# Seam between cross attention and self attention: a second PSUM bank for one transpose, one copy later, one group of products earlier

### What does this kernel compute?

```python
x = x + L0_xattn(layernorm(x), ctx_1024, mask, ...)   # 16 heads of 8 dims, 257 keys
x = x + L0_attn(layernorm(x), ...)                    # causal self attention, 32 keys
x = x + L0_ffn(layernorm(x), ...)
x = x + L1_xattn(layernorm(x), ctx_1024, ...)
x = x + L1_attn(layernorm(x), ...)
x = x + L1_ffn(layernorm(x), ...)

# _L0_xattn_ref, per sequence and head
scores = q @ k.T / sqrt(8) + (1 - mask) * -10000.0
z = softmax(scores) @ v                # then z @ wo.T + bo
# _L0_attn_ref, per sequence and head
scores = where(causal, q @ k.T / sqrt(8), -10000.0)
ctx = softmax(scores) @ v              # then ctx @ Wo + bo
```

### What was edited?

The turn of the second half of cross attention's last sequence goes to `scores[0]`, a bank whose last scores have been read, in place of `turned`, and waits for those reads (`maxed`) and not for the copy of the half before it (`p_copied`). Self attention's copy stage moves from 10 to 11, and that of its first group alone to 12 (tick 35, behind cross attention's last copy, where it was tick 33, ahead of the last two). Self attention's value products move from stage 17 to 16: for the first group that is tick 39, ahead of cross attention's last output product at tick 40; for the fourth group it is tick 63, ahead of the first group's output product of the same tick. Self attention's first scores also wait for cross attention's last turned copy.

```diff
     "sa": dict(
-        RSTD=1, NORMED=4, TURN=11, COPY=10, PRODUCT=13, SPLIT=16, BLOCK=16, SCORE=19, BOUND=21, MAXIMUM=23,
+        RSTD=1, NORMED=4, TURN=11, COPY=11, PRODUCT=13, SPLIT=16, BLOCK=16, SCORE=19, BOUND=21, MAXIMUM=23,
...
-        UPDATE=42, V_PRODUCT=17, VALUE=23, BIAS=36, INNER=23),
+        UPDATE=42, V_PRODUCT=16, VALUE=23, BIAS=36, INNER=23),
...
-    def group(self, stage):
+    def group(self, stage, first=None):
+
+        if first is not None and self.tick == self.timing.tick(0, first):
+            return Group(0)
         after = self.tick - self.timing.tick(0, stage)
-        return Group(self.timing.groups.index(after)) if after in self.timing.groups else None
+        if after not in self.timing.groups or (first is not None and after == self.timing.groups[0]):
+            return None
+        return Group(self.timing.groups.index(after))
...
+    def turn_bank(s, part):
+
+        return scores[0] if s == B - 1 and part == 1 else turned
...
             pe.wait_ge(exped, 2 * s + part + 1)
-            if 2 * s + part > 0:
+            bank = turn_bank(s, part)
+            if bank is not turned:
+                pe.wait_ge(maxed, B * NHG)
+            elif 2 * s + part > 0:
                 pe.wait_ge(p_copied, 2 * s + part)
...
-                    mm = nc.tensor.transpose(turned[:, at:at + P], probs[s % 2][:, 2 * part + i, c * P:(c + 1) * P],
+                    mm = nc.tensor.transpose(bank[:, at:at + P], probs[s % 2][:, 2 * part + i, c * P:(c + 1) * P],
...
-                                 turned, ACT.Copy).then_inc(p_copied, 1)
+                                 turn_bank(s, part), ACT.Copy).then_inc(p_copied, 1)
...
+FIRST_COPY = 12
...
-        g = step.group(COPY)
+        g = step.group(COPY, first=None if windowed else FIRST_COPY)
...
-            xa_end.update({"score": [end["scores"]], "qk": [end["key"]], "v": [end["turned"]], "pt": [end["z"]],
+            xa_end.update({"score": [end["scores"], end["turned"]], "qk": [end["key"]], "v": [end["turned"]], "pt": [end["z"]],
```

### What does the profiler show before the change?

How to read it: one execution, slowest core, us unless ns; L and a number is a source line. 1 busy time by engine, 2 the same in 40 slices (tenths; PEclk the granted TensorE clock), 3 DMA queues, 4 the chain that set the end, 5 groups by cost and what they waited for, 6 DMA issues and landing times.

```text
span 174.0 us, 5119 instructions; the slowest of 8 cores (169.6 to 174.0 us)
## 1 busy us (share of the span) xinstructions
PE 148.5 (85%) x1768; PEld 115.5 (66%) x1768; DVE 129.3 (74%) x511; ACT 109.8 (63%) x341; POOL 59.7 (34%) x112
## 2 busy tenths in 40 slices
PE   0768799999999999859768888989999688889993
PEld 0436568766876776647556656669988577669992
DVE  1446937796888788377779899999777756479894
ACT  0073469988898998716776456557697474584540
POOL 1226436072775040223003532246650565520000
PEclk9999999999999999996999999999999999999999
DMA  5699999999500000000000000000000000000011
GB/s 119 123 254 204 157 283 364 301 218 270 205 14 0 6 0 0 4 2 4 4 2 4 0 2 4 0 2 4 4 0 4 0 4 0 4 0 4 0 30 30
DMA packets 5368, 11.43 MB, mean 66 GB/s; under 512 B 608, under 2 KB 3552, under 8 KB 5216
## 3 DMA queue, kind: packets, MB, share of 16 engines
q1 hardware_dynamic: 4336, 10.33, 22.4%
q10 hardware_dynamic: 1008, 0.79, 1.9%
HBM read 10.86 MB, written 0.26 MB: 64 GB/s over the span
## 4 chain that ended last, share of the span: by engine, by line
PE 58%; DVE 16%; ACT 8%; issue 6%; DMA 6%; POOL 2%; SPq 1%; DVEq 0%; POOLq 0%; ACTq 0%
PE all_banks L411 9%; DMA all_x<-in_x_dram 6%; PE all_banks L508 5%; PE all_banks L523 5%; PE all_banks L1823 5%; PE all_banks L859 4%; PE all_banks L425 4%; PE all_banks L1837 4%; PE all_banks L490 4%; PE all_banks L848 3%; PE all_banks L875 2%; PE all_banks L883 2%; PE all_banks L1567 1%; ACT gelu_hidden L1585 1%; PE all_banks L931 1%
## 5 line engine op out<-in xcount | busy, mean ns | idle before, releaser
L553 ACT ACTIVATE xa_probs<-xa_masked,xa_neg_max 128x257 f32<-128x257 f32 x64 | 31.9, 502 | 0.1
L570 DVE CUSTOM_DVE_ANT_0 xa_masked<-all_banks,xa_mask 128x257 f32<-128x257 f32 x64 | 24.4, 420 | 7.9 <-PE all_banks L523 7.9
L542 ACT ACTIVATE xa_probs_t<-all_banks 128x512 f32<-128x512 f32 x32 | 18.9, 591 | 11.9 <-PE all_banks L411 11.2
L411 PE MATMUL all_banks<-all_constants,xa_probs 128*128 128x128 f32 x128 | 21.6, 294 | 1.1 <-ACT xa_probs_t L542 1.0
L411 PEld LDWEIGHTS all_banks<-all_constants,xa_probs 128*128 128x128 f32 x128 | 15.1, 150 | 5.2 <-issue 4.4
L425 PE MATMUL all_banks<-all_keys_t,all_matrices 128*128 128x257 f32 x32 | 12.5, 480 | 5.1 <-DMA all_keys_t<-in_ctx_t_dram 4.5
L523 PE MATMUL all_banks<-xa_k_t,xa_q_blocks 32*128 32x257 f32 x128 | 13.0, 479 | 1.9 <-DVE xa_neg_max L570 1.4
L1823 PE MATMUL all_banks<-late_x_t,all_matrices 128*128 128x256 f32 x40 | 11.9, 388 | 0.5 <-ACT moe_gate L1852 0.5
L387 POOL TENSOR_TENSOR xa_own_inv<-xa_inv_den,all_constants 128x512 f32<-128x512 f32 x4 | 4.2, 1047 | 23.7 <-DVE xa_inv_den L708 23.7
L553 ACT ACTIVATION_READ_ACCUMULATOR xa_probs<-xa_masked,xa_neg_max 128x1 f32 x64 | 12.3, 192 | 0.0
L490 PEld LDWEIGHTS all_banks<-all_matrices,xa_ctx_diff 128*128 128x128 f32 x64 | 10.0, 201 | 1.5 <-issue 0.5
(11 more groups left out here) (243 smaller groups left out, 376.1 us busy)
## 6 DMA issues: line engine op xcount, KB each, us to landing
all_matrices<-in_matrices_dram SPq DMA_DIRECT2D x1, 2756.5 KB, 20.7
all_keys<-in_ctx_rows_dram SPq DMA_DIRECT2D x4, 512.0 KB, 18.6
all_keys_t<-in_ctx_t_dram SPq DMA_DIRECT2D x3, 514.0 KB, 12.4
xa_mask<-in_mask_dram SPq DMA_DIRECT2D x3, 514.0 KB, 15.3
all_keys_t<-in_ctx_t_dram ACTq DMA_DIRECT2D x4, 128.5 KB, 8.2
all_rows<-in_rows_dram SPq DMA_DIRECT2D x1, 384.5 KB, 14.4
xa_mask<-in_mask_dram SPq DMA_DIRECT2D x2, 128.5 KB, 7.5
xa_mask<-in_mask_dram SPq DMA_DIRECT2D x1, 257.0 KB, 10.9
```

What stands on the lines that cost most here:

```text
L411: mm = nc.tensor.transpose(turned[:, at:at + P], probs[s % 2][:, 2 * part + i, c * P:(c + 1) * P], const["identity"])
L542: nc.scalar.activation(probs_t[s % 2][:, 2 * part:2 * part + 2, :, :].rearrange("p i c k -> p (i c k)"), turned, ACT.Copy).then_inc(p_copi ...
L553: last = nc.scalar.activation(probs[s % 2][:, i, :], masked[s % 2][:, i, :], ACT.Exp, bias=neg_max[:, s, i:i + 1], scale=-1.0, accum_out=d ...
L570: nc.vector.tensor_tensor_reduce(masked[s % 2][:, i, :], scores[i][:, 0:KEYS], mask_add[:, s * KEYS:(s + 1) * KEYS], 1.0, BIG, ALU.add, AL ...
```

### How long did it take before?

| | |
|---|---|
| median of 2 runs | 175.63 us (175.36 to 175.9) |
| profiled execution | 176.2 us, its span on the slowest core (core 5) 174.0 us |
| spans of the 8 cores | 169.6 to 174.0 us |
| TensorE busy | 148.5 us (85%) |
| VectorE busy | 129.3 us (74%) |
| ScalarE busy | 109.8 us (63%) |
| mean granted TensorE clock, by core | 0.979 to 1.000 |
| shares of the chain that ended last | TensorE 58%, VectorE 16%, ScalarE 8% |

### Faster or slower?

Run time went down by 0.65%.

| | before | changed |
|---|---|---|
| median | 174.77 us (26 executions) | 174.18 us (28 executions) |
| ratio, 95% interval | | 0.9935 [0.9908, 0.9963] |
| profiled execution, slowest core's span | 174.0 us (core 5) | 170.3 us (core 3) |
| spans of the cores | 169.6 to 174.0 us | 168.4 to 170.3 us |
| mean granted clock of the cores | 0.979 to 1.000 | 1.000 on all |

What follows compares the result with a forecast made beforehand. The prediction took the seam's time to be a chain through all engines, partly set by TensorE's program order. Gains of 0.9 + 0.2 + 0.1 = 1.2 us, plus 0.4 us of clock, led to 174.0 us, range 172.6 to 175.3 us.

Steps and rivals of the forecast that it cites:

- First value products: At the seam, self attention's first value products move into TensorE's 2.06 us idle time; first scores about 0.9 us earlier.
- Fourth group's value products: These products, 0.89 us on the chain, pass ahead of an output product waiting for a ScalarE copy; only 0.2 us counted.
- Second bank and later copy: Last half's turn no longer waits 0.69 us, but query and key products wait for the later copy; gain 0.1 us.
- The clock: Behind the long gap the clock fell to 0.50; a gap half as long may spare 0.4 us on the slowest core.
- The sum: Order terms 0.9 + 0.2 + 0.1 = 1.2 us, with 0.4 us of clock on top; forecast 174.0 us.
- The way to the other side: Clock falls later, under denser TensorE work, on the core ending last: about 176.5 us; slower by over 2% had 0.02.

Runs made afterwards that it cites:

- second comparison: The whole change timed once more against the kernel before, on the same chip, for the clocks of every core of both kernels; ratio 0.9984 [0.9933, 1.0036].

### Why was the prediction right, and what it had wrong?

The main cause of the gain is that self attention's first value products left the chain and ran in idle time of TensorE: 0.63 us of the 0.96 us that a core with full clock gained. With the value products of all groups moved and nothing else, such a core ends 0.80 us earlier (100.36 us behind cross attention's last exp, against 101.16), and 0.63 us of it are there by the first group's output product, ahead of where the fourth group's value products change places. The whole change gives 0.96 us (100.20). By the timed comparison the whole change is 0.9935 [0.9908, 0.9963] of the time before, which is 1.1 us; a second comparison gave 0.9984 [0.9933, 1.0036], which alone is not clear of no gain.

**First value products, forecast 0.9 us: right mechanism, mis-sized.** The step took the full 0.94 us of the products off the way to the first scores. With them moved and nothing else, the scores came 0.72 us earlier, and only 0.63 us remained at the first turn of self attention's probabilities. The forecast took the scores' place in TensorE's order for their only limit. They also wait for the key blocks, which VectorE begins only after cross attention's last z_t: before, these were ready 0.86 us ahead of the scores, after, the scores start 0.15 us behind them. That the key blocks are the limit is read from these times; no run moved them alone. Next, VectorE's own row of update, statistics and normalised rows sets when it can take the scores: before it idled 0.47 us for them, after not at all.

**Fourth group's value products, forecast 0.2 us: right in size.** The product behind came 0.9 us nearer to the output product, yet with the value products of groups two to four put back alone the end moved by only 0.16 us (100.36 against 100.20). The forecast's reason was that ScalarE and VectorE were nearly full there. VectorE was, busy for 3.9 of the 4 us behind; ScalarE was not, with 2.7 us. That VectorE held back the rest is argued from this and was not tested.

**Second bank and later copy, forecast 0.1 us: right.** Alone they moved the last output product by 0.14 us, and the ratio was 1.0003 [0.9963, 1.0043]. The 0.69 us for which the last turn of cross attention's probabilities had waited, and which the second bank removed, stood up again, the same 0.69 us, in front of the query and key products, since the copy that feeds them now follows cross attention's last copy on ScalarE. With that copy put back in front and the rest of the change kept, this wait was gone and the end came 0.72 us before that of the changed kernel (99.48 against 100.20). The bank by itself, added to the moved value products with the copy left in front, is worth 0.88 us (99.48 against 100.36). A wait taken off one instruction is worth only what the next in line allows. The Trainium skill, "PSUM — Partial Sum Buffer", section "Engine vs sequencer instructions", states that ScalarE's queue is strictly first in, first out and that matmuls start in program order; by that rule, the trace agrees: TensorE idled for the copy with the last sequence's value product ready behind.

**The clock, forecast 0.4 us: not shown, and the step behind it was too simple.** The forecast was that a gap half as long spares part of the half-speed time. On the share of cores it does: with the same products run as well in the gap, but nothing taken off the chain, the cores that saw a half-speed stretch (a mean clock under 0.9965) fell from 131 of 152 to 26 of 80, with the times of undisturbed cores unchanged. The whole change had 31 of 80, and 101 of 232 in the executions of the first comparison. But where TensorE's clock still fell from 2.4 to 1.2 GHz at the seam it stayed there longer: in the traces for about 3.4 us on all five such cores of the kernel before, and for about 6.8 us on all four of the changed kernel. On such a core the end is 102.3 us behind the last exp, against 101.9 to 102.1 in the kernel before with 3.4 us of half speed begun at the seam and 102.6 with one begun around 87 us. The time is that of the slowest of eight cores, and all ten timed executions of the second comparison had a disturbed core. So the rarer stretches hardly show in the metric; what they are worth in it stays open, as the ratio's interval there is 1% wide.

The Trainium skill, "TensorE: Matmul & The Clock Gate", section "What's actually happening", states that the gate chooses between 1.2 and 2.4 GHz by how busy the engine has been recently. The trace agrees: the granted clock went from 1.00 to 0.50 behind an idle time of 2.06 us, and filling that time made it rarer.

**The sum.** Forecast 1.2 us of order and 0.4 us of clock from 175.63 us, 174.0 us. Measured on undisturbed cores 0.96 us, by the timed ratio 1.1 us, median 174.18 us. Part of the nearness is luck: the kernel before, timed more often, had a median of 174.77 us and not 175.63, so a starting point 0.9 us too high made up for a gain forecast at 1.6 us that was 0.6 us by the medians and 1.1 us by the ratio. The way to the other side, a half-speed stretch in a worse place, is real on single cores (up to 2.2 us at the end) but did not turn the result.

### What carries over to other kernels?

When a wait is removed, look at what else the same engine has in line and who feeds that: here a wait of 0.69 us moved two instructions on, and putting one copy back in front would have been worth 0.72 us. Work moved out of a chain into idle time is worth its duration only as far as the other waits of what follows it have slack: here 0.94 us of products met key blocks that were ready 0.86 us ahead, and the scores came 0.72 us earlier. So read that slack from the trace before adding up. Align the traces of both kernels at one event ahead of the change and use cores with full clock: that resolves a tenth of a microsecond where the timed ratio had an interval of half a per cent or more. Do not compare the slowest cores of two executions as they are: here they differed by 3.7 us, 2.0 us of it from ahead of the changed place.

### What did the runs show of the hardware?

In the kernel before, whose order leaves TensorE idle for 2.06 us at the seam, 249 of 304 cores (118 of 152 and 131 of 152) had a half-speed stretch somewhere in the execution; in its trace it lay right behind this idle time on five cores of eight and around 87 us on two. With the second bank and the later copies alone, which keep the gap, it was 80 of 80; with 1.1 us of products in the gap it was 37 of 80 (eight of them at a mean of 0.82 to 0.84), 31 of 80 and 26 of 80 in three kernels. In the traces each half-speed stretch ahead of the end took about 3.4 or about 6.8 us; one cost 0.7 to 0.9 us at the end when begun right at the seam, 1.1 to 1.5 us when begun at 85 to 90 us, and 2.0 to 2.2 us when it lasted 6.8 us. The longer kind stood only at the seam and only in kernels with the later copy, on 8 of 32 traced cores; with the copy in front it was on none of 32. Why was not tried.
